# Attention layers: TensorE's work taken in groups of three slots

## What was changed

`GROUP = 3` is new. TensorE's list takes three slots at a time: first all score tiles of the three slots, in their order of before, then the values products that fall due in them, then the small work of the three. In ScalarE's list the copy of a finished quad of heads (`copy_quad`) moves up, from behind the copies of `x`, `o` and the projections to straight behind the exponential. VectorE's and GpSimd's lists, the buffers and all waits are as they were.

```diff
+GROUP = 3
...
             def item(it, par):
                 tail, tail_end, maxima, projections = runs(it)
-                for n in range(TILES):
-
-                    first, end = issued(n - 1), issued(n)
-                    for m in range(first, end):
-                        score_t(it, par, m)
-                    if maxima:
-                        score(it + 1, 1 - par, n)
+                for g in range(0, TILES, GROUP):
+
+                    slots = range(g, min(g + GROUP, TILES))
+                    first, end = issued(slots[0] - 1), issued(slots[-1])
+                    for n in slots:
+                        for m in range(issued(n - 1), issued(n)):
+                            score_t(it, par, m)
+                        if maxima:
+                            score(it + 1, 1 - par, n)
                     for m in range(first, end):
                         if m % 4 == 3 and m >= 7:
                             weigh_values(it, par, m // 4 - 1)
-                    between(it, par, n, tail, tail_end, maxima, projections)
+                    for n in slots:
+                        between(it, par, n, tail, tail_end, maxima, projections)
...
                 for m in range(TILES):
                     exps(it, m)
+                    if m in (20, 36, 52):
+                        copy_quad(it, m // 16 - 1)
                     if m == 0 and maxima and tail:
                         keep_values(it + 1, 1 - par)
...
-                    if m in (20, 36, 52):
-                        copy_quad(it, m // 16 - 1)
                     if m == issued(40) - 1 and tail:
                         affine_h(it - 1, w)
```

## The program it belongs to

```python
def layer(xc, p):
    ...
    qs = (xc @ wq.T).reshape(B, S, H, 2, F)       # H=8, F=8: 16 groups
    ks_ = (xc @ wk.T).reshape(B, S, H, 2, F)
    scores = jnp.einsum('bqhif,bkhif->ibhqk', qs, ks_) * F ** (-0.5)
    atts = jax.nn.softmax(scores, axis=-1)
    att = atts[0] - dw * atts[1]
    vs = (xc @ wv.T).reshape(B, S, H, D // H)
    o = jnp.einsum('bhqk,bkhe->bqhe', att, vs)
    o = o / jnp.sqrt(jnp.mean(o * o, axis=(-2, -1), keepdims=True) + RMS_EPS) * rw
    xa = (o.reshape(B, S, D) @ wo.T + bob) * (1.0 - dw)
    xc = xa + xc
    h = _layernorm(xc, g1, bn1)
    h = jax.nn.gelu(h @ w1.T + bb1, approximate=False)
    xc = h @ w2.T + bb2 + xc
```

## Baseline

| | |
|---|---|
| time, median of 3 | 4775.08 us (4770.69 to 4775.34) |
| profiled execution | 4777.98 us, span 4776.1 us |
| busy over the span: TensorE, VectorE, ScalarE, GpSimd | 83%, 76%, 67%, 38% |
| busy from 1900 to 2500 us: TensorE, VectorE, ScalarE | 567.96, 486.12, 482.22 us of 600 |
| granted TensorE clock from 1700 to 4300 us | 1.00 |
| one item, from its `down` at slot 3 to the next item's (2484.92 to 2541.73 us) | 56.81 us |

### Its profile

One profiled execution on the slowest core, in us unless ns is written; L12 is line 12 of the kernel. 1 busy time (PEld: TensorE's weight loads), 2 busy tenths in 40 slices (PEclk: granted clock), 3 DMA queues, 4 the chain that ended last, 5 costly groups with the idle time before them and its releaser, 6 DMA issues. The chain is left out here.

```text
span 4776.1 us, 79185 instructions
## 1 busy us (share of the span) xinstructions
PE 3987.9 (83%) x24162; PEld 1435.4 (30%) x24162; DVE 3636.6 (76%) x8224; ACT 3198.9 (67%) x5743; POOL 1831.9 (38%) x2585
## 2 busy tenths in 40 slices
PE   3554555699999999999999999999999999999954
PEld 1222222123333333333333333333333333333323
DVE  4666666688888888888888888888888888888729
ACT  1222222178878888877887888887788788888744
POOL 4343331223343433333334443333343344333338
PEclk7666667599999999999999999999999999999975
DMA  3112111223222232222322222232222222223112
GB/s 106 52 58 64 50 58 40 75 80 94 84 84 91 84 92 89 91 88 84 95 84 85 90 86 91 89 92 87 84 95 84 87 88 88 91 87 95 50 58 67
DMA packets 388026, 386.64 MB, mean 81 GB/s; under 512 B 104280, under 2 KB 341256, under 8 KB 385904
## 3 DMA queue, kind: packets, MB, share of 16 engines
q1 hardware_dynamic: 381472, 369.15, 25.0%
q0 software_dynamic: 6144, 12.60, 1.0%
HBM read 234.92 MB, written 146.53 MB: 80 GB/s over the span
## 5 line engine op out<-in xcount | busy, mean ns | idle before, releaser
L576 DVE TENSOR_REDUCE mx<-s_ps 128x1 f32<-128x512 f32 x4096 | 2613.8, 682 | 612.3 <-PE s_ps L313 602.1
L477 ACT ACTIVATE probs<-st_ps 128x512 f32<-128x512 f32 x4096 | 2243.7, 605 | 756.8 <-PE st_ps L301 745.2
L313 PE MATMUL s_ps<-k_ops,q_ops 48*128 48x512 bf16 x4096 | 1301.2, 387 | 19.0 <-DMA k_ops<-scr_k 3.7
L301 PE MATMUL st_ps<-q_ops,k_ops 51*128 51x512 bf16 x4096 | 1198.8, 383 | 36.2 <-ACT probs L477 35.7
L325 PE MATMUL o_ps<-probs,v_ops 128*32 128x512 f32 x8192 | 1094.5, 606 | 72.7 <-ACT oT_raw L482 72.5
L301 PEld LDWEIGHTS st_ps<-q_ops,k_ops 51*128 51x128 bf16 x4096 | 274.8, 94 | 1147.6 <-ACT probs L477 924.8
L716 POOL CAST m_parts<-mxT 128x32 bf16<-128x32 f32 x128 | 27.1, 212 | 1087.2 <-DVE mxT L582 1087.2
L313 PEld LDWEIGHTS s_ps<-k_ops,q_ops 48*128 48x128 bf16 x4096 | 298.1, 94 | 328.0 <-DVE mx L576 264.8
L1147 ACT ACTIVATE t_probs<-t_st_ps 125x512 f32<-125x512 f32 x256 | 145.0, 595 | 281.4 <-PE t_st_ps L1067 280.1
L746 POOL TENSOR_SCALAR o_neg<-o_norm,ndw 128x512 f32<-128x512 f32 x64 | 99.8, 1559 | 577.8 <-DVE o_norm L593 577.8
L393 PE MATMUL work_ps<-wt,u 128*128 128x128 f32 x2048 | 299.7, 291 | 4.7 <-ACT u L520 4.7
(11 more groups left out here) (194 smaller groups left out, 4454.7 us busy)
## 6 DMA issues: line engine op xcount, KB each, us to landing
scr_q<-parts SPq DMA_DIRECT2D x384, 128.0 KB, 1.9
scr_k<-parts SPq DMA_DIRECT2D x384, 128.0 KB, 1.9
q_ops<-scr_q SPq DMA_DIRECT2D x512, 96.0 KB, 2.3
k_ops<-scr_k SPq DMA_DIRECT2D x512, 96.0 KB, 2.3
wt<-in_w_tail SPq DMA_DIRECT2D x64, 708.0 KB, 4.5
xs<-x_hist SPq DMA_DIRECT2D x64, 256.0 KB, 2.8
xt<-x_hist SPq DMA_DIRECT2D x64, 256.0 KB, 2.8
x_hist<-x SPq DMA_DIRECT2D x64, 256.0 KB, 2.0
```

The lines of the kernel that those rows point to most:

```text
L301: mm(st_ps[t % 3][:], k_ops[par][rows, g // 2, kt * P:(kt + 1) * P], q_ops[par][rows, g // 2, :], start=True, stop=True).then_inc(st_ready, 1)
L313: mm(s_ps[t % 3][:], q_ops[par][rows, g // 2, qt * P:(qt + 1) * P], k_ops[par][rows, g // 2, :], start=True, stop=True).then_inc(s_ready, 1)
L477: A(probs[:, s % 4, n % 4, :], st_ps[t % 3][:], ACT.Exp, scale=SCALE).then_inc(exp_done, 1)
L576: V.reduce_max(mx[:, f, c:c + 1], s_ps[t % 3][:], AX.X).then_inc(s_taken, 1)
```

## Measured

The kernel now needs 11.5% more time.

The changed kernel took 5324.95 us (5296.59 to 5343.42) against 4775.21 us (medians of four executions each): a ratio of 1.1146, 95% interval 1.1099 to 1.1193. Its profiled execution took 5314.05 us, with a span of 5312.2 us. TensorE is busy for 80% of that span, VectorE for 68%, ScalarE for 60%. VectorE and ScalarE have no more work than before (3626.7 us busy against 3636.6, and 3177.4 against 3198.9). TensorE runs the same 24162 matmuls, but its busy time has grown from 3987.9 to 4235.8 us.

The account below looks back on a forecast made before the run. TensorE, with matmuls busy 95% of the time, was taken to set the attention stage's pace; 12.6 us of waits, less 5 and 1.1, gave 6.5 us an item, 415 us over 64 items: 5190 us, between 4990 and 5340.

Parts of the forecast that it names:

- the order of single slots: ScalarE's and VectorE's lists stay by slot, so copies, normalises and the add block ready work: 3.8 and 5.6 us an item.
- the MLP add of slot 13: VectorE's add stands ahead of maxima while it waits for later TensorE work: 1.0 us an item.
- the normalise of slot 15: VectorE's normalise waits for TensorE's transposes ahead of one or two maxima: 1.6 us an item.
- the copy of slot 18: ScalarE's copy waits for later TensorE work ahead of three exponentials with tiles already made: 2.0 us an item.
- The other five places: ScalarE's copies for slots 22 and 40, 0.9 us each; VectorE's normalises in slots 34, 37, 57: 1.1, 1.1, 0.8 us.
- The fourth tile: In eight groups a fourth transposed tile waits for the buffer of the group's first: 8 x 0.4 = 3.2 us an item.
- The waits as a whole: Net loss an item in the attention stage: 12.6 - 5 - 1.1 = 6.5 us.
- what falls together: Of the 12.6 us of waits, about 5 us coincide with each other or with waits TensorE already has.
- the places named: Fourth tiles, ScalarE's three copies, VectorE's four normalises and MLP add: 12.6 us of TensorE waits an item.
- fewer runs of pairs: Some 33 runs of score-tile pairs an item become 22 on TensorE, saving about 1.1 us.
- The way to a faster kernel: Waits hide behind one another, only fewer runs of pairs count: 70 us less, 4705 us; faster by over 0.2%: chance 0.06.

## Looking back

### Why the prediction was right, and what it left out

The prediction was: slower, near 5190 us, between 4990 and 5340. Measured were 5324.95 us against 4775.21 us, near the upper end.

**The main cause: the other engines' lists kept the order of single slots, and TensorE had to wait for it.** ScalarE and VectorE take their lists in order. In the new order of TensorE the transpose or projection of a slot comes behind all score tiles of three slots and a values product. A copy or a normalise that waits for it stood ahead of exponentials or maxima whose tiles were ready, and held their buffers: ScalarE waited 2.58 us for one transpose with three such exponentials behind it, and TensorE then 1.18 us for a buffer. With ScalarE's three copies moved behind the last exponential of their group alone, the kernel took 5089.49 us; with VectorE's add and four normalises moved behind the last maximum of theirs alone, 5114.84 us; with both, 4893.59 us. That is 431 of the 550 us, and TensorE still took three slots at a time. Part of it is the clock, which fell less often. Items at full clock, from one gelu to the next (it comes once an item), show the order by itself: 56.8 us before, 63.15 us in threes (with only slots 0 to 5 taken singly), 61.2 us with ScalarE's copies moved, 60.0 us with VectorE's work moved, 57.5 us with both.

**Where TensorE waits: right nearly place by place.** It had been worked out that TensorE loses 1.0 us after the MLP add of slot 13, 1.6 after the normalise of slot 15, 2.0 after the copy of slot 18. Counted from rows of one item against 0.76 us for three undisturbed pairs and 0.98 us for four tiles, the groups behind them lost: slots 15 to 17, from 2710.24 to the values product at 2712.01, 1.77 - 0.76 = 1.0 us; slots 18 to 20, from 2713.59 to 2715.98, 2.39 - 0.98 = 1.4 us; slots 21 to 23, 1.2 us ahead of the group and 0.5 us in it, some 1.7 us. The other five places come out at 1.2 and 1.0 us for ScalarE (0.9 each worked out, for slots 22 and 40) and 1.0, 0.8 and 0.8 for VectorE (1.1, 1.1 and 0.8, for slots 34, 37 and 57).

**The fourth tile: the wait was sized right.** A group of four that waits for nothing else takes 1.39 us up to its values product, 0.4 us more than 0.98, as forecast. It is found in fewer than eight groups, as some stand behind a longer wait.

**The waits as a whole: 6.5 us an item were forecast, 6.3 measured at full clock.** With slots 0 to 5 taken singly and all others in threes, nine items kept the clock at 1.00; they took 63.15 us against 56.8 us before. The 5 us taken off for what falls together had no row of its own, so a part of this closeness is luck. In the rows of one item the places named lose some 10.7 us, not 12.6, and the 2.7 us that a matmul had waited in an item before (114.7 us in 42 items) are gone: 1.9 and 2.7, 4.6 us in place of 5.

**The step that failed: the clock was taken to stay as it was.** The sum had only waits at full clock: 12.6 us, less 5 that fall together, less 1.1 for fewer runs of pairs, 6.5 us an item. On average over the whole kernel an item grew by 9.0 us, from 56.4 to 65.4. The granted clock had been 1.00 all through the items; in the changed kernel it fell to the lower level (1.2 of 2.4 GHz) in every item from 2000 to 4400 us, and was 0.96 on average. That is (1 - 0.9625) / 0.5 = 7.5% of 65.4 us, 4.9 us at half speed, worth at most 2.5 us an item or 150 us in all. A down projection took 1.97 us there and not 1.16. Items of one kernel that differ in the clock alone show what it cost. With slots 0 to 5 taken singly, items with some 7 us at half speed took 65.4 to 65.8 us and not 63.15. In the changed kernel, items with some 3.5 us at half speed took 64.9 us and those with twice as much 66.5 us. By these, the 4.9 us cost some 2 us an item. The Trainium skill ("TensorE: Matmul & The Clock Gate", "A second HAM failure mode: psum-queue depth-cycling") tells of a kernel that cycles through PSUM banks, in which TensorE idles often but only briefly between groups of matmuls and the clock yet swings between half and full rate. This trace agrees in that the longest single wait of a matmul was 1.2 us.

**The fall is not tied to a place in the item, and what brings it on is not shown.** With slots 0 to 5 taken singly again, the fall at the item's start was gone, falls near slot 24, which the changed kernel has in some items, had become the rule, the mean stayed 0.96 and the kernel took 5279.7 us. With the fourth tile made after the values product, the clock fell for 10 us after slots 15 to 23, the mean was 0.92 and the kernel took 5494.59 us, 170 us more than without that edit, though it takes a wait away. Nor does the amount of waiting settle it. From 2000 to 4400 us the matmuls of the kernel before waited 114.7 us in all, at a clock of 1.00. With both orders moved and the fourth tile late they waited 76.0 us, at 0.94.

**The way to a faster kernel, fewer runs of pairs, 70 us less,** did not show. With both orders right and at full clock an item took 57.5 us, against 56.8 us before, though TensorE changes between kinds of work less often. The fourth tiles' waits eat a part of the saving of 1.1 us: with the fourth tile made late as well, items with the same time at half speed took 58.2 and not 58.7 us, 0.5 us less. The rest is not separated.

The accounts for an item from 2000 to 4400 us: 8.8 us more (65.6 against 56.8), some 2 of them the clock, the rest there at full clock too: the waits, less what fewer runs save. Moving both orders takes back 7.0 (65.6 to 58.6), and of the 1.8 us that stay 0.7 are there at full clock and 1.1 are the clock. The other half of the change, the copy of a finished quad moved up, was not run alone; TensorE's wait for that copy, 49.4 us from 2000 to 4400 us before, is not in the list of waits any more.

### What to carry to other kernels

When one engine's work is regrouped, go through the lists of the engines that serve it: whatever waits for a result that now comes later must stand behind everything that is ready earlier, above all where it holds one of few buffers. Before a reordering that makes a busy TensorE wait, look at its granted clock and allow for a fall: here, with thirteen waits an item (304 + 183 in 36.7 items) of 0.5 us on average and 1.2 us at most, the clock fell in every item, and that cost some 2 us on top of 6.3. And judge an edit that removes a wait by the clock too: the same edit can be slower because the clock falls elsewhere. Where items of one trace differ in the clock alone, compare them: that gives the price of the fall, and the price of everything else without it.

### What was not expected of the hardware

- With both orders moved and the fourth tile late, TensorE's matmuls were busy for 579.15 of 600 us by the rows, more than the 567.96 us of the kernel before, but the granted clock was 0.94 against 1.00. Busy time in the profile does not tell whether the clock holds; matmuls of half speed are themselves longer.
- Falls last unequally long with the same code: in that run one fall covered 3030 to 3034 us and the next, an item later, 3088 to 3099 us, and so on in turn.
- Time at half speed cost less than half of itself: 0.3 to 0.5 us for each us in the items compared above.
- Three pairs of a score tile and a transposed tile take 0.76 us (2703.91 to 2704.67 in the changed kernel), as the two of a pair start together. Where two transposed tiles are made in a row, the same stretch takes 0.97 us without any wait, be it with a fourth tile (2752.46 to 2753.43 in the changed kernel) or with three (3039.60 to 3040.57 with both orders moved and the fourth tile late): the order of the tiles costs as much as one tile more.
